# Six steps instead of four made k by k at the beginning of a two-layer kernel, with W1's pieces laid out for it

## The chip, the cores and the metric

The kernel runs on one core of a Trainium2 chip. The metric is the device time of one execution in microseconds (us), the median of several runs. A core has a matrix engine (TensorE, PE in the rows, its weight loads PEld), VectorE (DVE), ScalarE (ACT), GpSimd (POOL) and SyncE (SP), which here issues most of the transfers. Each takes its instructions from its own queue, and they signal each other by semaphores.

## The reference

```python
h = gelu(einsum('bni,ih->bnh', x, W1) + b1)              # exact gelu
y = concat([h @ W2 + b2, h @ We[idx[b]] + be[idx[b]]])   # 192 shared and 64 expert columns
x1 = x + y
out = x1 + einsum('bnh,boh->bno', x1, L1[idx[b]]) + l1_bias[idx[b]]
```

x is 2 x 1024 x 256, W1 is 256 x 1024, and all is float32.

## The kernel before

Everything is transposed: features lie on the 128 partitions, tokens run along the free side. The 2048 tokens are cut into four blocks t of 512. A step s is a pair (t, j) of a block and one of eight tiles j of 128 hidden features, so there are 32 steps, numbered s = 8 t + j. There are three products:

- product a (`product_a`, and `first_steps` for the first few steps): a bank of `a_ps` gets W1's tile j times x, over two halves k of the 256 input features;
- product b (`product_b`): `y_ps`, two banks for the two halves c of the 256 output features, accumulates over the eight steps of a block;
- product c (`product_c`), once a block: `z_ps`, two banks, gets the second layer times x1.

For accuracy each operand is split into a high part (rounded to float32r) and a low part (the rest), and each product is made of three matmuls: high by high, high by low, low by high. So step s of product a is six matmuls of 512 columns (two k, three parts), and so is product b of one step (two c, three parts).

ScalarE makes the high parts of x, W1 and the weights v of product b (`split_x_hi`, `split_w1_hi`, `split_v_hi`) and two gelus per step (`gelu`, L311 for h_hi and L312 for h_full). VectorE makes all low parts (`split_x_lo` L385, `split_w1_lo` L390, `split_v_lo` L400 and L403, `split_h` L422), rounds the W1 pieces listed in `W1_BY_DVE` (`round_w1` L395), and adds biases and residuals. The order on each engine is written out by hand. `split_ahead(s)`, on both, places the splits of what is needed later behind the gelu (or `split_h`) of step s; behind step 5 stand the splits of the next block's x.

TensorE runs product b four steps (`LAG`) behind product a. Step s of product a waits until the gelu of step s - 4 has read the bank that it takes, and in a new block until that block's x_hi and x_lo are there. The beginning differs: `first_steps` makes the first `FIRST` steps k by k, that is all of them with k 0 first, then all with k 1, so that the work can begin when only half of x and W1 have arrived. Ahead of it `warm_up` runs matmuls on zeros. W1 comes in pieces `(k0, k1, j0, j1)`; `loads` gives the order in which pieces lie in memory, and `sync_program` the order in which SP issues them.

Of the kernel before, what the change touches and what calls it, by code (L numbers as in the profile page):

```python
# [24 lines left out]
ACT = mybir.ActivationFunctionType  # L25
# [4 lines left out]
A_BANKS = 4  # L30
H_SLOTS = 5
LAG = 4
FIRST = 4
WARM = 12
HALF = TOK // 2

W1_PIECES = [(0, 1, 0, 2), (0, 1, 2, FIRST), (1, 2, 0, 2), (1, 2, 2, FIRST), (0, 2, FIRST, 6), (0, 2, 6, 8)]  # L40
W1_BY_DVE = (0, 4)
V_PIECES = [(0, 2), (2, 4), (4, 8)]
WE_FIRST = 4
# [2 lines left out]
def loads(NT, KI, SH):  # L46

    x = [("x", n, hi - lo) for n, (_, _, lo, hi) in enumerate(x_pieces(NT, KI))]
    w1 = [("w1", n, (k1 - k0) * (j1 - j0) * P) for n, (k0, k1, j0, j1) in enumerate(W1_PIECES)]
    w2 = [("w2", n, (hi - lo) * SH) for n, (lo, hi) in enumerate(V_PIECES)]  # L50
    return [w1[0], x[0], x[1], w1[1], x[2]] + w1[2:5] + [w2[0], w1[5]] + w2[1:] + x[3:]


def x_pieces(NT, KI):
# [11 lines left out]
def two_layer_kernel(nc, xw, idx, b1, expert_w, expert_b, out):  # L66
# [10 lines left out]
    OC = D // P  # L77
# [23 lines left out]
    with ExitStack() as ctx:  # L101
# [35 lines left out]

        y_last = a_ps[2]

        def z_bank(c, n):  # L140

            return z_ps[c] if n == 0 else a_ps[c]
# [61 lines left out]
        def sync_program(sp):  # L204
            def load_w1(n):
                k0, k1, j0, j1 = W1_PIECES[n]
                part = piece("w1", n)
                sp.dma_start(w1_part(w1_raw, n), part.rearrange("p (k j c) -> p k j c", k=k1 - k0, j=j1 - j0))\
                    .then_inc(w1_in[n], 16)

            def load_w2(n):
                lo, hi = V_PIECES[n]
                sp.dma_start(w2_raw[:, lo:hi].rearrange("p j c -> p (j c)"),
                             piece("w2", n)).then_inc(w2_in[n], 16)

            def load_x(t, k):
                sp.dma_start(x_raw[:, t, k], piece("x", 1 + t * KI + k)).then_inc(x_in[t][k], 16)


            load_w1(0)  # L220
            sp.dma_start(x_raw[:, 0, 0, 0:HALF], piece("x", 0)).then_inc(x_first_in, 16)
            sp.dma_start(x_raw[:, 0, 0, HALF:TOK], piece("x", 1)).then_inc(x_in[0][0], 16)
            load_w1(1)
            load_x(0, 1)
            load_w1(2)
            load_w1(3)
            load_w1(4)
            load_w2(0)

            sp.wait_ge(idx_in, 16)  # L230

            def load_expert_first(b):

                e = bass.ds(sp.value_load(idx_sb[0:1, b:b + 1], min_val=0, max_val=E - 1), 1)
                sp.dma_start(ex_raw[:, b, 0:WE_FIRST * PART],
                             expert_w[e, 0:P * WE_FIRST * PART].rearrange("e (p n) -> p (e n)", p=P)).then_inc(we_in[b], 16)
                return e

            def load_expert_rest(b, e):
                sp.dma_start(ex_raw[:, b, WE_FIRST * PART:],  # L240
                             expert_w[e, P * WE_FIRST * PART:].rearrange("e (p n) -> p (e n)", p=P)).then_inc(ex_in[b], 16)
                sp.dma_start(eb_col[:, b], expert_b[e].rearrange("e p n -> p (e n)")).then_inc(eb_in[b], 16)

            first_expert = load_expert_first(0)
            load_w1(5)
            load_w2(1)
            load_w2(2)
            load_expert_rest(0, first_expert)
            for t in range(1, NT):
                for k in range(KI):  # L250
                    load_x(t, k)
                if t < B:
                    load_expert_rest(t, load_expert_first(t))
            for t in range(NT):
                for n, cols in enumerate(columns(t, NT)):
                    if t < NT - 1:
                        for c in range(OC):
                            sp.wait_ge(o_ready, out_count(t, c, n))
                            sp.dma_start(out_part(t, c, n), o_sb[:, t % 2, c, cols]).then_inc(stored[t % 2], 16)
                    else:  # L260

                        c = OC - 1
                        sp.wait_ge(o_ready, OC * t + n + 1)
                        sp.dma_start(out_part(t, c, n), o_sb[:, t % 2, c, cols]).then_inc(stored[t % 2], 16)
            for n in range(2):
                sp.wait_ge(stored[n], 16 * OC * sum(len(columns(t, NT)) for t in range(n, NT, 2)))
# [19 lines left out]
        def scalar_program(act):  # L286
# [19 lines left out]
            def gelu(s):  # L306
                act.wait_ge(a_done, s + 1)
                if s >= H_SLOTS:
                    act.wait_ge(b_done, s - H_SLOTS + 1)
                j = s % NJ  # L310
                nc.scalar.activation(h_hi[:, s % H_SLOTS], a_ps[s % A_BANKS][:], ACT.Gelu, bias=b1_col[:, j:j + 1])  # L311
                nc.scalar.activation(h_full[:, s % H_SLOTS], a_ps[s % A_BANKS][:], ACT.Gelu,  # L312
                                     bias=b1_col[:, j:j + 1]).then_inc(gelu_done, 1)

            def split_x1_hi(t, c):
                for n, cols in enumerate(columns(t, NT)):
                    act.wait_ge(x1_ready, x1_count(t, c, n))
                    if t >= 2:
# [9 lines left out]
            nc.scalar.activation(x_hi[:, 0, 0, HALF:TOK], x_raw[:, 0, 0, HALF:TOK],  # L328
                                 ACT.Copy).then_inc(x_hi_ready[0][0], 1)
            split_w1_hi(1)  # L330
            act.wait_ge(x_in[0][1], 16)
            nc.scalar.activation(x_hi[:, 0, 1, 0:HALF], x_raw[:, 0, 1, 0:HALF],  # L332
                                 ACT.Copy).then_inc(x_hi_ready[0][1], 1)
            split_w1_hi(2)
            split_w1_hi(3)
            act.wait_ge(b1_in, 16)

# [44 lines left out]
        def vector_program(dve):  # L382
# [62 lines left out]
            def residual_out(t):  # L445
# [3 lines left out]
                for n, cols in enumerate(columns(t, NT)):  # L449
                    for c in range(0 if t < NT - 1 else OC - 1, OC):  # L450
# [14 lines left out]
            nc.vector.tensor_tensor(x_lo[:, 0, 0, HALF:TOK], x_raw[:, 0, 0, HALF:TOK],  # L465
                                    x_hi[:, 0, 0, HALF:TOK].bitcast(F32), ALU.subtract).then_inc(x_lo_ready, 1)
            split_w1_lo(1)
            dve.wait_ge(x_in[0][1], 16)
            nc.vector.tensor_copy(x_hi[:, 0, 1, HALF:TOK], x_raw[:, 0, 1, HALF:TOK]).then_inc(x_hi_ready[0][1], 1)
            split_x_lo(0, 1)  # L470
            split_w1_lo(2)
            split_w1_lo(3)
            round_w1(4)
            split_w1_lo(4)
# [64 lines left out]
        def tensor_program(pe):  # L539
# [14 lines left out]
            def first_steps():  # L554

                halves = [slice(0, HALF), slice(HALF, TOK)]

                def half(j, w, x, cols):
                    nc.tensor.matmul(a_ps[j][:, cols], w[:, 0, j], x[:, 0, 0, cols], start=False, stop=False)  # L559

                wait_w1_hi(0)
                pe.wait_ge(x_first_hi, 1)
                for j in range(2):
                    half(j, w1_hi, x_hi, halves[0])
                pe.wait_ge(x_first_lo, 1)
                for j in range(2):
                    half(j, w1_hi, x_lo, halves[0])
                pe.wait_ge(x_hi_ready[0][0], 1)
                for j in range(2):
                    half(j, w1_hi, x_hi, halves[1])  # L570
                pe.wait_ge(w1_lo_ready, 1)
                for cols in halves:
                    for j in range(2):
                        half(j, w1_lo, x_hi, cols)
                pe.wait_ge(x_lo_ready, 1)
                for j in range(2):
                    half(j, w1_hi, x_lo, halves[1])
                for k in range(KI):
                    for j in range(2 if k == 0 else 0, FIRST):
                        n = w1_piece_of(k, j)  # L580
                        if j == 0:
                            pe.wait_ge(x_hi_ready[0][k], x_hi_parts(0, k))
                        wait_w1_hi(n)
                        nc.tensor.matmul(a_ps[j][:], w1_hi[:, k, j], x_hi[:, 0, k], start=(k == 0), stop=False)  # L584
                        if j == 0:
                            pe.wait_ge(x_lo_ready, k + 1)
                        nc.tensor.matmul(a_ps[j][:], w1_hi[:, k, j], x_lo[:, 0, k], start=False, stop=False)  # L587
                        pe.wait_ge(w1_lo_ready, n + 1)
                        last = nc.tensor.matmul(a_ps[j][:], w1_lo[:, k, j], x_hi[:, 0, k], start=False,  # L589
                                                stop=(k == KI - 1))  # L590
                        if k == KI - 1:
                            last.then_inc(a_done, 1)

            def product_a(s):

                t, j = divmod(s, NJ)
                pe.wait_ge(gelu_done, s - A_BANKS + 1)
                bank = a_ps[s % A_BANKS]
                for k in range(KI):
                    n = w1_piece_of(k, j)  # L600
                    if j == 0:
# [93 lines left out]

            warm_up()
            first_steps()
            for s in range(FIRST, STEPS):
                product_a(s)
                if s % NJ == LAG + 1 and s > NJ:  # L700
                    product_c(s // NJ - 1)
                if s >= LAG:
                    product_b(s - LAG, range(OC))

            for s in range(STEPS - LAG, STEPS):
                product_b(s, range(OC - 1))
# [59 lines left out]
```

## Time and profile before

| | |
|---|---|
| median of 3 runs | 107.0 us (106.92 to 107.0) |
| the profiled execution | 106.6 us |
| its span, first to last instruction | 105.3 us |
| PE busy | 102.1 us, 478 matmuls |
| ACT busy | 58.8 us |
| DVE busy | 54.8 us |
| transfers | 7.17 MB |

The profiled execution is 1.3 us longer than its span, which is what lies around the instructions. Times of rows count from the start of the span. In a row of the timeline the first number is the start, the second the duration; matmuls overlap, so the distance between the starts of two is what one costs.

### The profile page before, as it was taken

How to read it: one execution, taken by the hardware profiler on the slowest of the kernel's cores; microseconds unless marked ns; L12 is line 12 of the kernel's file. 1: busy time of each engine (PE TensorE's matmuls, PEld its weight loads, DVE VectorE, ACT ScalarE, POOL GpSimd, SP SyncE). 2: the span in 40 equal slices, each digit the busy share in tenths (PEclk: the TensorE clock that was granted, in tenths of full speed). 3: DMA queues.
4: the chain of work that ended last, by engine and by line, in shares of the span. 5: the costliest groups of instructions: out<-in, count | busy, mean ns of one | idle time of the engine just before them, and what ended most of it. 6: DMA issues, size and time to landing. Idle time of an engine off the chain costs nothing.

```text
span 105.3 us, 1310 instructions
## 1 busy us (share of the span) xinstructions
PE 102.1 (97%) x478; PEld 84.5 (80%) x478; DVE 54.8 (52%) x99; ACT 58.8 (56%) x104; POOL 1.4 (1%) x7
## 2 busy tenths in 40 slices
PE   6999999999999999999999999999999999999991
PEld 5578888888888888888888888888888888888990
DVE  0678789755589770273228652246225920127951
ACT  4258998996689652444449480444446740440431
POOL 5000000000000000000000000000000000000000
PEclk9999999999999999999999999999999999999999
DMA  2989999000000000005000000004100000002205
GB/s 81 251 255 283 281 364 369 12 6 0 0 0 3 3 0 0 6 0 199 0 0 0 0 0 0 0 0 151 54 0 0 0 0 0 0 0 103 102 0 199
DMA packets 5192, 7.17 MB, mean 68 GB/s; under 512 B 834, under 2 KB 3138, under 8 KB 5186
## 3 DMA queue, kind: packets, MB, share of 16 engines
q1 hardware_dynamic: 4864, 6.82, 19.6%
q10 hardware_dynamic: 290, 0.26, 0.7%
q8 instruction: 4, 0.07, 0.2%
q14 instruction: 2, 0.02, 0.1%
q0 software_dynamic: 32, 0.00, 0.0%
HBM read 4.99 MB, written 2.10 MB: 67 GB/s over the span
## 4 chain that ended last, share of the span: by engine, by line
PE 97%; DVE 0%; issue 0%
PE y_ps L628 13%; PE y_ps L627 13%; PE y_ps L626 13%; PE a_ps L611 12%; PE a_ps L608 12%; PE a_ps L605 12%; PE z_ps L655 3%; PE z_ps L651 3%; PE z_ps L650 3%; PE a_ps L559 2%; PE a_ps L589 1%; PE a_ps L584 1%; PE z_ps L545 1%; PE a_ps L587 1%; PE a_ps L549 1%; PE z_ps L547 1%
## 5 line engine op out<-in xcount | busy, mean ns | idle before, releaser
L422 DVE TENSOR_TENSOR h_lo<-h_full,h_hi 128x512 fp32r<-128x512 f32 x32 | 22.1, 691 | 38.6 <-ACT h_full L312 38.4
L311 ACT ACTIVATE h_hi<-a_ps,b_col 128x512 fp32r<-128x512 f32 x32 | 22.1, 692 | 33.1 <-PE a_ps L611 32.0
L626 PE MATMUL y_ps<-h_hi,v_lo 128*128 128x512 f32 x60 | 23.3, 389 | 0.0
L627 PE MATMUL y_ps<-h_hi,v_hi 128*128 128x512 f32 x60 | 23.3, 389 | 0.0
L628 PE MATMUL y_ps<-h_lo,v_hi 128*128 128x512 f32 x60 | 23.3, 389 | 0.0
L312 ACT ACTIVATE h_full<-a_ps,b_col 128x512 f32<-128x512 f32 x32 | 22.0, 688 | 0.0
L605 PE MATMUL a_ps<-x_hi,w_hi 128*128 128x512 f32 x56 | 21.8, 389 | 0.0
L608 PE MATMUL a_ps<-x_lo,w_hi 128*128 128x512 f32 x56 | 21.8, 389 | 0.0
L611 PE MATMUL a_ps<-x_hi,w_lo 128*128 128x512 f32 x56 | 21.8, 389 | 0.0
L626 PEld LDWEIGHTS y_ps<-h_hi,v_lo 128*128 128x128 f32 x60 | 11.3, 188 | 2.4
L627 PEld LDWEIGHTS y_ps<-h_hi,v_hi 128*128 128x128 f32 x60 | 11.3, 188 | 2.4
L628 PEld LDWEIGHTS y_ps<-h_lo,v_hi 128*128 128x128 f32 x60 | 11.3, 188 | 2.3
L608 PEld LDWEIGHTS a_ps<-x_lo,w_hi 128*128 128x128 f32 x56 | 10.5, 188 | 2.2
L605 PEld LDWEIGHTS a_ps<-x_hi,w_hi 128*128 128x128 f32 x56 | 10.5, 188 | 2.2
L611 PEld LDWEIGHTS a_ps<-x_hi,w_lo 128*128 128x128 f32 x56 | 10.5, 188 | 2.2
L320 ACT ACTIVATE x_hi<-x_full 128x512 fp32r<-128x512 f32 (+1 forms) x10 | 5.4, 548 | 5.8 <-DVE x_full L435 3.9
L435 DVE SCALAR_TENSOR_TENSOR x_full<-y_ps,eb_col,x_raw 128x512 f32<-128x512 f32 (+1 forms) x8 | 5.2, 684 | 3.7 <-PE y_ps L628 3.6
L441 DVE TENSOR_TENSOR x_lo<-x_full,x_hi 128x512 fp32r<-128x512 f32 (+1 forms) x8 | 4.7, 620 | 0.1
L452 DVE TENSOR_SCALAR o_sb<-z_ps,eb_col 128x512 f32<-128x512 f32 (+1 forms) x7 | 4.7, 706 | 0.1
L650 PE MATMUL z_ps<-x_hi,l_lo 128*128 128x512 f32 x12 | 4.7, 389 | 0.0
L651 PE MATMUL z_ps<-x_hi,l_hi 128*128 128x512 f32 x12 | 4.7, 389 | 0.0
L385 DVE TENSOR_TENSOR x_lo<-x_raw,x_hi 128x512 fp32r<-128x512 f32 x7 | 4.6, 685 | 0.2 <-ACT x_hi L332 0.2
(81 smaller groups left out, 87.2 us busy)
## 6 DMA issues: line engine op xcount, KB each, us to landing
x_raw<-xw SPq DMA_DIRECT2D x7, 256.0 KB, 4.9
out<-o_sb SPq DMA_DIRECT2D x6, 256.0 KB, 2.1
ex_raw<-expert_w SPq DMA_DIRECT2D x2, 384.0 KB, 5.0
w_raw<-xw SPq DMA_DIRECT2D x4, 128.0 KB, 3.0
w_raw<-xw SPq DMA_DIRECT2D x2, 256.0 KB, 4.1
w_raw<-xw SPq DMA_DIRECT2D x2, 192.0 KB, 4.0
w_raw<-xw SPq DMA_DIRECT2D x1, 384.0 KB, 4.7
x_raw<-xw SPq DMA_DIRECT2D x2, 128.0 KB, 2.3
```

Of the source, the lines that this page charges most:

```text
L311: nc.scalar.activation(h_hi[:, s % H_SLOTS], a_ps[s % A_BANKS][:], ACT.Gelu, bias=b1_col[:, j:j + 1])
L312: nc.scalar.activation(h_full[:, s % H_SLOTS], a_ps[s % A_BANKS][:], ACT.Gelu, bias=b1_col[:, j:j + 1]).then_inc(gelu_done, 1)
L320: nc.scalar.activation(x1_hi[:, t % 2, c, cols], x1_full[:, t % 2, c, cols], ACT.Copy).then_inc(x1_hi_ready, 1)
L422: nc.vector.tensor_tensor(h_lo[:, n], h_full[:, n], h_hi[:, n].bitcast(F32), ALU.subtract).then_inc(h_ready, 1)
L605: nc.tensor.matmul(bank[:], w1_hi[:, k, j], x_hi[:, t, k], start=(k == 0), stop=False)
L608: nc.tensor.matmul(bank[:], w1_hi[:, k, j], x_lo[:, t, k], start=False, stop=False)
L611: last = nc.tensor.matmul(bank[:], w1_lo[:, k, j], x_hi[:, t, k], start=False, stop=(k == KI - 1))
L626: nc.tensor.matmul(y_ps[c][:], v_lo[:, b, j, out_cols], h_hi[:, n], start=(j == 0), stop=False)
L627: nc.tensor.matmul(y_ps[c][:], v_hi[:, b, j, out_cols], h_hi[:, n], start=False, stop=False)
L628: last = nc.tensor.matmul(y_ps[c][:], v_hi[:, b, j, out_cols], h_lo[:, n], start=False, stop=(j == NJ - 1))
L650: nc.tensor.matmul(z_ps[c][:], l1_lo[:, b, k, out_cols], hi, start=(k == 0), stop=False)
L651: nc.tensor.matmul(z_ps[c][:], l1_hi[:, b, k, out_cols], hi, start=False, stop=False)
```

## The change

The steps made k by k go from four to six. Steps 4 and 5 need banks while the four of `a_ps` are taken, and get the two of `z_ps`. Product b of steps 0 and 1, which used to stand behind steps 4 and 5 of product a, now follows the first six steps. W1's pieces are cut anew: the first and the second stay, k 0 of steps 4 and 5 is a piece by itself, and k 1 of steps 2 to 5 is one piece, which VectorE rounds. The new piece is loaded and split ahead of x of k 1.

```diff
-FIRST = 4
+FIRST = 6
...
-W1_PIECES = [(0, 1, 0, 2), (0, 1, 2, FIRST), (1, 2, 0, 2), (1, 2, 2, FIRST), (0, 2, FIRST, 6), (0, 2, 6, 8)]
+W1_PIECES = [(0, 1, 0, 2), (0, 1, 2, 4), (0, 1, 4, FIRST), (1, 2, 0, 2), (1, 2, 2, FIRST), (0, 2, FIRST, 8)]
 W1_BY_DVE = (0, 4)
...
+        def a_bank(s):
+
+            return z_ps[s - A_BANKS] if A_BANKS <= s < FIRST else a_ps[s % A_BANKS]
...
             load_w1(1)
+            load_w1(2)
             load_x(0, 1)
-            load_w1(2)
             load_w1(3)
...
-                nc.scalar.activation(h_hi[:, s % H_SLOTS], a_ps[s % A_BANKS][:], ACT.Gelu, bias=b1_col[:, j:j + 1])
+                nc.scalar.activation(h_hi[:, s % H_SLOTS], a_bank(s)[:], ACT.Gelu, bias=b1_col[:, j:j + 1])
...
             split_w1_hi(1)
+            split_w1_hi(2)
             act.wait_ge(x_in[0][1], 16)
...
-            split_w1_hi(2)
             split_w1_hi(3)
...
             split_w1_lo(1)
+            split_w1_lo(2)
             dve.wait_ge(x_in[0][1], 16)
...
             split_x_lo(0, 1)
-            split_w1_lo(2)
             split_w1_lo(3)
...
-                        nc.tensor.matmul(a_ps[j][:], w1_hi[:, k, j], x_hi[:, 0, k], start=(k == 0), stop=False)
+                        nc.tensor.matmul(a_bank(j)[:], w1_hi[:, k, j], x_hi[:, 0, k], start=(k == 0), stop=False)
...
             first_steps()
+            for s in range(FIRST - LAG):
+                product_b(s, range(OC))
             for s in range(FIRST, STEPS):
                 product_a(s)
                 if s % NJ == LAG + 1 and s > NJ:
                     product_c(s // NJ - 1)
-                if s >= LAG:
-                    product_b(s - LAG, range(OC))
+                product_b(s - LAG, range(OC))
```

On TensorE, in first_steps, the matmuls from step 3 of k 0 to step 0 of k 1; the bank's number is the step's, and z_ps0 and z_ps1 are steps 4 and 5. Before:

```order
L584 MATMUL a_ps3<-x_hi,w1_hi 128x512
L587 MATMUL a_ps3<-x_lo,w1_hi 128x512
L589 MATMUL a_ps3<-x_hi,w1_lo 128x512
L584 MATMUL a_ps0<-x_hi,w1_hi 128x512
L587 MATMUL a_ps0<-x_lo,w1_hi 128x512
L589 MATMUL a_ps0<-x_hi,w1_lo 128x512
```

After:

```order
L588 MATMUL a_ps3<-x_hi,w1_hi 128x512
L591 MATMUL a_ps3<-x_lo,w1_hi 128x512
L593 MATMUL a_ps3<-x_hi,w1_lo 128x512
L588 MATMUL z_ps0<-x_hi,w1_hi 128x512
L591 MATMUL z_ps0<-x_lo,w1_hi 128x512
L593 MATMUL z_ps0<-x_hi,w1_lo 128x512
L588 MATMUL z_ps1<-x_hi,w1_hi 128x512
L591 MATMUL z_ps1<-x_lo,w1_hi 128x512
L593 MATMUL z_ps1<-x_hi,w1_lo 128x512
L588 MATMUL a_ps0<-x_hi,w1_hi 128x512
L591 MATMUL a_ps0<-x_lo,w1_hi 128x512
L593 MATMUL a_ps0<-x_hi,w1_lo 128x512
```

Six matmuls now stand between step 3 of k 0 and step 0 of k 1, whose last matmul completes step 0.

On ScalarE, from the gelus of step 4 to the first gelu of step 6, where the splits of the second block's x stand. Before:

```order
L311 ACTIVATE h_hi<-a_ps0,b1_col 128x512
L312 ACTIVATE h_full<-a_ps0,b1_col 128x512
L304 ACTIVATE l1_hi<-ex_raw 128x512
L311 ACTIVATE h_hi<-a_ps1,b1_col 128x512
L312 ACTIVATE h_full<-a_ps1,b1_col 128x512
L289 ACTIVATE x_hi<-x_raw 128x512 x2
L311 ACTIVATE h_hi<-a_ps2,b1_col 128x512
```

After:

```order
L315 ACTIVATE h_hi<-z_ps0,b1_col 128x512
L316 ACTIVATE h_full<-z_ps0,b1_col 128x512
L308 ACTIVATE l1_hi<-ex_raw 128x512
L315 ACTIVATE h_hi<-z_ps1,b1_col 128x512
L316 ACTIVATE h_full<-z_ps1,b1_col 128x512
L293 ACTIVATE x_hi<-x_raw 128x512 x2
L315 ACTIVATE h_hi<-a_ps2,b1_col 128x512
```

Nothing moves here but the banks that the gelus read; the splits of x keep their place behind step 5.

## Rows read from the trace of the kernel before

**Rows 1.** Page: busy us (share), instructions; the chain that ended last by engine.

```profile
PE 102.1 (97%) x478; PEld 84.5 (80%) x478; DVE 54.8 (52%) x99; ACT 58.8 (56%) x104; POOL 1.4 (1%) x7
...
PE 97%; DVE 0%; issue 0%
```

**Rows 2.** Timeline of PE: start us, duration us, engine, line, operation, out<-in, count.

```profile
7.09 0.40 PE L584 MATMUL a_ps<-x_hi,w_hi 128*128 128x512 f32 x1
7.32 0.40 PE L587 MATMUL a_ps<-x_lo,w_hi 128*128 128x512 f32 x1
7.57 0.50 PE L589 MATMUL a_ps<-x_hi,w_lo 128*128 128x512 f32 x1
7.91 0.40 PE L584 MATMUL a_ps<-x_hi,w_hi 128*128 128x512 f32 x1
...
10.00 0.39 PE L605 MATMUL a_ps<-x_hi,w_hi 128*128 128x512 f32 x1
...
12.73 0.39 PE L605 MATMUL a_ps<-x_hi,w_hi 128*128 128x512 f32 x1
...
15.45 0.39 PE L605 MATMUL a_ps<-x_hi,w_hi 128*128 128x512 f32 x1
```

**Rows 3.** Timeline of DVE and of PEld at the wait of 7.57.

```profile
7.09 0.42 DVE L390 TENSOR_TENSOR w_lo<-w_raw,w_hi 128x256 fp32r<-128x256 f32 x1
...
7.56 0.19 PEld L589 LDWEIGHTS a_ps<-x_hi,w_lo 128*128 128x128 f32 x1
```

**Rows 4.** Timeline of ACT; last a stretch: PE, PEld, DVE, ACT, POOL busy, PEclk, DMA, GB/s.

```profile
8.17 0.69 ACT L311 ACTIVATE h_hi<-a_ps,b_col 128x512 fp32r<-128x512 f32 x1 [1.09 <-PE a_ps L589]
...
9.94 0.69 ACT L311 ACTIVATE h_hi<-a_ps,b_col 128x512 fp32r<-128x512 f32 x1
...
17.14 0.63 ACT L304 ACTIVATE l_hi<-ex_raw 128x512 fp32r<-128x512 f32 x1 [0.30 <-DVE ex_raw L412]
...
18.82 0.63 ACT L289 ACTIVATE x_hi<-x_raw 128x512 fp32r<-128x512 f32 x1
...
8.17:19.45 11.28, 11.28 (x51) 9.32 (x50) 9.27 (x18) 10.97 (x22) 0.00 (x0) 1.00 0.90 300
```

**Rows 5.** Timeline of DVE, 18.9 to 20.9.

```profile
18.96 0.69 DVE L422 TENSOR_TENSOR h_lo<-h_full,h_hi 128x512 fp32r<-128x512 f32 x1 [0.46 <-ACT h_full L312]
19.57 0.68 DVE L385 TENSOR_TENSOR x_lo<-x_raw,x_hi 128x512 fp32r<-128x512 f32 x1
20.18 0.68 DVE L385 TENSOR_TENSOR x_lo<-x_raw,x_hi 128x512 fp32r<-128x512 f32 x1
```

**Rows 6.** Timeline of PE at step 8, the second block's first.

```profile
20.89 0.39 PE L605 MATMUL a_ps<-x_hi,w_hi 128*128 128x512 f32 x1
21.11 0.39 PE L608 MATMUL a_ps<-x_lo,w_hi 128*128 128x512 f32 x1
```

**Rows 7.** Timeline of ACT and DVE where loads are first used.

```profile
5.12 0.42 ACT L293 ACTIVATE w_hi<-w_raw 128x256 fp32r<-128x256 f32 x1 [0.75 <-DMA w_raw<-xw]
6.03 0.42 ACT L332 ACTIVATE x_hi<-x_raw 128x256 fp32r<-128x256 f32 x1 [0.49 <-DMA x_raw<-xw]
...
8.35 0.43 DVE L395 CAST w_hi<-w_raw 128x512 fp32r<-128x512 f32 x1 [0.51 <-DMA w_raw<-xw]
8.82 0.69 DVE L390 TENSOR_TENSOR w_lo<-w_raw,w_hi 128x512 fp32r<-128x512 f32 x1
```

**Rows 8.** Timeline of DVE and PEld at product b of step 0.

```profile
10.55 0.28 DVE L403 TENSOR_TENSOR v_lo<-ex_raw,v_hi 128x128 fp32r<-128x128 f32 x1
...
11.14 0.19 PEld L626 LDWEIGHTS y_ps<-h_hi,v_lo 128*128 128x128 f32 x1
```

**Rows 9.** Timeline of SP's issues; page 6: count, KB each, us to landing.

```profile
9.50 0.91 SPq L217 DMA_DIRECT2D x_raw<-xw  x2
...
x_raw<-xw SPq DMA_DIRECT2D x7, 256.0 KB, 4.9
```

More of the change, by code:

```diff
@@ L50, in loads @@
     w2 = [("w2", n, (hi - lo) * SH) for n, (lo, hi) in enumerate(V_PIECES)]
-    return [w1[0], x[0], x[1], w1[1], x[2]] + w1[2:5] + [w2[0], w1[5]] + w2[1:] + x[3:]
+    return [w1[0], x[0], x[1], w1[1], w1[2], x[2]] + w1[3:5] + [w2[0], w1[5]] + w2[1:] + x[3:]
 def x_pieces(NT, KI):
@@ L310, in gelu @@
                 j = s % NJ
-                nc.scalar.activation(h_hi[:, s % H_SLOTS], a_ps[s % A_BANKS][:], ACT.Gelu, bias=b1_col[:, j:j + 1])
-                nc.scalar.activation(h_full[:, s % H_SLOTS], a_ps[s % A_BANKS][:], ACT.Gelu,
+                nc.scalar.activation(h_hi[:, s % H_SLOTS], a_bank(s)[:], ACT.Gelu, bias=b1_col[:, j:j + 1])
+                nc.scalar.activation(h_full[:, s % H_SLOTS], a_bank(s)[:], ACT.Gelu,
                                      bias=b1_col[:, j:j + 1]).then_inc(gelu_done, 1)
@@ L583, in first_steps @@
                         wait_w1_hi(n)
-                        nc.tensor.matmul(a_ps[j][:], w1_hi[:, k, j], x_hi[:, 0, k], start=(k == 0), stop=False)
+                        nc.tensor.matmul(a_bank(j)[:], w1_hi[:, k, j], x_hi[:, 0, k], start=(k == 0), stop=False)
                         if j == 0:
                             pe.wait_ge(x_lo_ready, k + 1)
-                        nc.tensor.matmul(a_ps[j][:], w1_hi[:, k, j], x_lo[:, 0, k], start=False, stop=False)
+                        nc.tensor.matmul(a_bank(j)[:], w1_hi[:, k, j], x_lo[:, 0, k], start=False, stop=False)
                         pe.wait_ge(w1_lo_ready, n + 1)
-                        last = nc.tensor.matmul(a_ps[j][:], w1_lo[:, k, j], x_hi[:, 0, k], start=False,
+                        last = nc.tensor.matmul(a_bank(j)[:], w1_lo[:, k, j], x_hi[:, 0, k], start=False,
                                                 stop=(k == KI - 1))
@@ L597, in product_a @@
                 pe.wait_ge(gelu_done, s - A_BANKS + 1)
-                bank = a_ps[s % A_BANKS]
+                bank = a_bank(s)
                 for k in range(KI):
```

## The prediction

> **What bounds the kernel now.** I read the share of each engine, the chain that ended last and the clock first: TensorE is busy for 97% of the span, the chain lies on it for the same 97%, and a stretch from the middle shows a granted clock of 1.00, the 2.4 GHz level [rows 1, 4]. So the end is set by TensorE's own instructions, whose number does not change, and by the places where it waits. A change of their order can only move those waits. Next I read TensorE's matmuls one by one. In the first steps (k by k) nine of them take 10.00 - 7.91 = 2.09 us, 0.232 each; in the later ones twelve take 15.45 - 12.73 = 2.72 us, 0.227 each [rows 2]. One wait stands out. The matmul at 7.57 lasts 0.50 where its neighbours last 0.40, so it really started at 7.67, while 7.32 + 0.232 = 7.55 was possible: a loss of 0.12 us. It waited for the low part of W1 of k 1, which VectorE finished at 7.09 + 0.42 = 7.51; the weight load followed at 7.56, 0.05 later, and its matmul 0.11 after that [rows 2, 3]. These two steps, 0.05 and 0.11, are what I use for every wait below: a matmul must have its operand 0.16 us ahead.
>
> Then I looked for the engine that is late without stopping TensorE yet. From the first gelu at 8.17 to the end of the split of the second block's x at 18.82 + 0.63 = 19.45 ScalarE is busy for 10.97 of 11.28 us [rows 4]. It runs through a queue of gelus and splits that cannot be done before step 0 is complete, and it is the one to watch.
>
> **The change part by part.**
>
> *The order in first_steps.* The total of matmuls is the same; steps 4 and 5 of k 0 (six matmuls) now come ahead of step 0 of k 1. What this removes is the 0.12 us wait: the x of k 1 and its W1 get six matmuls, 1.39 us, more time. What it moves is the end of step 0, from the third matmul of k 1 to the same one six matmuls later: 6 x 0.232 = 1.39, less the 0.12 removed = 1.27 us. ScalarE sits idle ahead of the first gelu, waiting for just this matmul [rows 4], so gelu 0 starts at 8.17 + 1.27 = 9.44.
>
> *ScalarE's queue.* Between gelu 0 and the split of x of the second block nothing is added or removed; the rows of both kernels are the same there but for the bank read. Six gelus, the v splits, W1's last piece and the l1 split follow one another with 0.31 us of idle time in 11.28. That idle time is a wait for VectorE, which itself works from ScalarE's results, so it moves along. The end of step 1 comes at about 10.05 (the third matmul of step 1 in k 1, at 7.09 + 11 x 0.232 = 9.64, and 0.40), ahead of gelu 1 at 9.94 + 1.27, so the other steps hold nothing up. The whole queue therefore moves by 1.27 us.
>
> *VectorE behind it.* It takes x_lo of the second block's k 0 right after h_lo of step 5, at 19.57 for 0.68, and that of k 1 at 20.18 for 0.68 [rows 5]. h_lo of step 5 waited for ScalarE's gelu (0.46 us idle), so this moves by 1.27 as well: x_lo of k 0 is ready at 20.25 + 1.27 = 21.52, that of k 1 at 20.86 + 1.27 = 22.13.
>
> *Step 8 on TensorE.* It begins the second block. Its second matmul reads x_lo of k 0, and stands at 21.11 before [rows 6]; the operand was ready 0.86 ahead, of which 0.16 is needed: 0.70 us of slack. Step 8 keeps its place in TensorE's order, with 24 matmuls of steps 4 to 7 and 24 of product b ahead of it in both kernels. Afterwards the matmul can start at 21.52 + 0.16 = 21.68. That is 0.57 us later than before: 1.27 - 0.70. Without the wait TensorE would have been there at about 21.04 (below), so the row should show a wait of about 0.64. The first matmul (x_hi of k 0, ready at 19.45 + 1.27 = 20.72) costs 0.06 of it. x_lo of k 1 is needed at 21.68 + 3 x 0.227 = 22.36 and is ready at 22.13 + 0.16 = 22.29; it just makes it. After that TensorE has no more waits to give time back from, so the 0.57 stays to the end.
>
> *The gain on the way.* TensorE reaches product b of step 0 at 7.09 + 24 x 0.232 = 12.66 and step 6 at 12.66 + 12 x 0.227 = 15.38, 0.07 earlier than 15.45. This is lost at step 8, since what decides there is ScalarE.
>
> *The other waits of b.* v_lo of the first piece was ready at 10.83 for a weight load at 11.14 [rows 8]; it moves to 12.10, and the load to 12.43. The 0.31 of slack stays at 0.33: cost nothing.
>
> *W1's pieces and the queue of loads.* SP issues the new piece (k 0, steps 4 and 5) ahead of x of k 1. W1's second piece was used at 5.12 and x of k 1 (256 KB) at 6.03 [rows 7]; the new 128 KB piece lands between the two. Its high part takes ScalarE 0.42, so it is there by 6.45, its low part by 6.92, and its matmuls need them at 6.93 and 7.39. x of k 1 slips by about half of 0.91 us, to 6.49; its low part is ready near 7.65 and is wanted at 8.71 - 0.16. The piece with steps 2 to 5 of k 1 has the same bytes ahead of it as the piece it replaces, whose rounding VectorE began at 8.35 and whose low part ended at 9.51 [rows 7]; it is wanted at 10.18. All of this I cost at nothing. The cover is 0.48 us at its thinnest. Without it, lateness in the first two loads adds one for one, since it delays step 0, while lateness in the last is swallowed by the wait at step 8.
>
> *The banks.* Steps 4 and 5 use the third product's banks. Their first other user is step 13, long after, and the gelus read another bank with the same shapes. No row has a gelu from those banks; I take nothing, with 0.1 us either way as bounds.
>
> Sum: the cost is +0.57 us (0.54 if the six matmuls run at 0.227; 0.7 as upper bound with the banks' price). Against its own execution, 106.6 us with a span of 105.3, this gives a span of 105.9 and 107.2 us. The timed runs have a median of 107.0, 0.4 above it; with the middle of 0.54 and 0.57 the forecast is 107.55 us.
>
> **A rule of the skill.** ScalarE split the second block's x only at 18.82, though its loads were issued from 9.50 on and such a load takes 4.9 us to land [rows 5, 9]: the split stood behind the gelus. The Trainium skill, "TensorE: Matmul & The Clock Gate", section "Architectural detail: the array is 16x 32x32, not 1x 128x128", says that ScalarE and VectorE take their instructions strictly in order and that only TensorE may pull a weight load ahead. By that rule the split is late by 1.27 and my sum holds; without it the ready split could overtake a waiting gelu, and only the 0.07 us of gain would be left, 106.93. The trace agrees with the rule.
>
> **The rivals.**
>
> *A, the wait at step 8:* as above, 107.55. For it: the idle 1.1 us of ScalarE ahead of gelu 0 ends with TensorE's matmul, and hardly any idle time follows. Chance 0.66.
>
> *B, the wait at k 1 is larger in the timed runs.* They lie 0.4 above the profiled one. If that 0.4 is late loads at k 1, the removed wait is 0.52 and not 0.12, the shift only 0.87, and the cost 0.17: 107.2. Against it: nothing shows where the 0.4 is. In general the cost is 0.69 less the removed wait, so no difference remains from 0.69 on. Chance 0.14.
>
> *C, not slower: ScalarE catches up.* If the queue between gelu 0 and the x split gets shorter by 0.57 or more, the wait moved off k 1 is all that is left, -0.07: 106.93. For it speaks the 0.31 of idle time and that gelus last 0.70 on average in this stretch, under loads. Against it: the idle time is tied to VectorE's work on the same results, and even all of it leaves 0.26 of cost. Chance 0.10.
>
> *D, more than forecast:* the first new load or x of k 1 is late by more than its cover and step 0 ends 0.3 later still: 107.9. Against it are the 0.48 and 0.9 of cover. Chance 0.10.
>
> **How the numbers follow.** A difference under 0.2%, 0.21 us, cannot be told from none. Slower: most of A and all of D, and a little of B, 0.75. Same: most of B, half of C and the foot of A, 0.17. Faster: the rest of C and B, 0.08. The range for 8 in 10 reaches from 106.9, which takes in B and C, to 107.8, with most of A's bound; A's own range is 107.4 to 107.75.
>
> **What would show it.** Right: gelu 0 begins near 9.4; the waits list has a new one of TensorE (its weight loads) on VectorE's x_lo, some 0.6 us, at 20.9 to 21.7; ScalarE is gapless up to it; the low-part wait at k 1 is gone. Wrong: no wait at the second block's first step; gelu 0 before 9.2; a wait at product b of step 0 or at the new W1 piece.

## The result, and the profile after

The changed kernel takes 107.42 us (median of 13 runs, 106.98 to 107.97) against 107.0 us before (median of 13, 106.55 to 107.57). The ratio is 1.0046, with a 95% interval of 1.0026 to 1.0065, so it is slower by 0.49 us (0.28 to 0.70). Here and below a difference is the ratio less one, times the median before; it is not the difference of the two medians, which is 0.42 here. In a second comparison the ratio was 1.0053 (1.0030 to 1.0077), 0.57 us. The forecast was 107.55, 0.55 above the kernel before. Of twelve executions of the kernel with both remedies (below) one, in a slow state, took 173.8 us, and its ratio is over the other eleven.

The page of the changed kernel, first the span, then busy times and the chain by engine:

```profile
span 106.7 us, 1308 instructions
...
PE 103.3 (97%) x478; PEld 85.5 (80%) x478; DVE 54.8 (51%) x99; ACT 58.7 (55%) x104; POOL 1.4 (1%) x7
...
PE 86%; ACT 8%; DVE 3%; issue 1%; ACTq 0%
```

Against [rows 1] the share of TensorE is unchanged, but the chain that ended last no longer lies wholly on it: 8% of it runs over ScalarE and 3% over VectorE. The span is 1.4 us longer, more than the 0.5 of the timed runs; the reason comes below.

Who waited for whom in the changed kernel (engine, line, waited for: us in total, times, longest), from 4 to 23 us:

```profile
ACT h_hi L315 <- PE a_ps L593: 3.0, 1, 3.0
...
PEld a_ps L612 <- DVE x_lo L389: 0.6, 1, 0.6
PEld a_ps L609 <- issue: 0.4, 1, 0.4
```

ScalarE idles 3.0 us ahead of gelu 0 where it idled 1.1 [rows 4], and TensorE's weight loads have two new waits, the second without a named releaser. The timelines of the same kernel show where. First ScalarE and VectorE:

```profile
10.22 0.69 ACT L315 ACTIVATE h_hi<-a_ps,b_col 128x512 fp32r<-128x512 f32 x1 [2.95 <-PE a_ps L593]
...
20.87 1.15 ACT L293 ACTIVATE x_hi<-x_raw 128x512 fp32r<-128x512 f32 x2
...
21.01 0.69 DVE L426 TENSOR_TENSOR h_lo<-h_full,h_hi 128x512 fp32r<-128x512 f32 x1 [0.46 <-ACT h_full L316]
21.62 0.68 DVE L389 TENSOR_TENSOR x_lo<-x_raw,x_hi 128x512 fp32r<-128x512 f32 x1
```

From the start of gelu 0 to that of the x split is 20.87 - 10.22 = 10.65 us, exactly 18.82 - 8.17 of [rows 4]; to the end of x_lo it is 22.30 - 10.22 = 12.08, as 20.25 - 8.17 of [rows 4, 5]. The queue keeps its length. Then TensorE and its weight loads at step 8:

```profile
21.29 0.39 PE L632 MATMUL y_ps<-h_lo,v_hi 128*128 128x512 f32 x1
21.64 0.47 PE L609 MATMUL a_ps<-x_hi,w_hi 128*128 128x512 f32 x1
22.36 0.50 PE L612 MATMUL a_ps<-x_lo,w_hi 128*128 128x512 f32 x1 [0.25 <-DVE x_lo L389]
22.70 0.40 PE L615 MATMUL a_ps<-x_hi,w_lo 128*128 128x512 f32 x1
...
22.36 0.19 PEld L612 LDWEIGHTS a_ps<-x_lo,w_hi 128*128 128x128 f32 x1 [0.56 <-DVE x_lo L389]
```

x_lo is ready at 22.30, the weight load follows at 22.36 and the matmul really starts at 22.47 (0.50 long where 0.39 is usual). Without the wait it would have started at 21.29 + 2 x 0.227 = 21.74. TensorE loses 0.73 us there, 0.20 of it already at the matmul before (21.64, 0.47 long, so it really starts at 21.72 where 21.52 was possible). It takes 12.25 us from gelu 0 to this matmul, against 21.11 - 8.17 = 12.94 before, so step 8 absorbs 0.69 of whatever delays gelu 0.

Gelu 0 itself starts 2.05 later than in [rows 4], not 1.27. The rest lies ahead of the change, in the first twelve matmuls. The costliest groups there, one form a row (line, engine, operation, shapes, count | busy us, mean ns | idle us), first the changed kernel:

```profile
L563 PE MATMUL a_ps<-x_hi,w_lo 128*128 128x256 f32 x4 | 1.1, 415 | 0.0
```

and the kernel before:

```profile
L559 PE MATMUL a_ps<-x_hi,w_lo 128*128 128x256 f32 x4 | 0.6, 281 | 0.0
```

The same matmuls last 415 ns in one execution and 281 in the other. The twelve of them start at 3.81 and are over at 6.51 (2.70 us), against 3.97 and 5.63 (1.66 us). So the first 512-column matmul starts 0.88 us later (6.51 against 5.63), and these 0.88 of the 1.4 us between the two spans are the first matmuls. The next section shows that they vary from execution to execution in both kernels. The other 0.5 is the change.

### The profile page after: what moved, and what is told of

The parts are those of the page before. It is cut to its first block, busy times and chain, and to the rows that moved or that the text cites. A ratio compares the mean times of both kernels' runs of the same rounds, so it can differ in the third digit from the quotient of the medians.

```text
span 106.7 us, 1308 instructions
## 1 busy us (share of the span) xinstructions
PE 103.3 (97%) x478; PEld 85.5 (80%) x478; DVE 54.8 (51%) x99; ACT 58.7 (55%) x104; POOL 1.4 (1%) x7
## 2 busy tenths in 40 slices
DMA packets 5064, 7.17 MB, mean 67 GB/s; under 512 B 834, under 2 KB 2882, under 8 KB 5058
## 4 chain that ended last, share of the span: by engine, by line
PE 86%; ACT 8%; DVE 3%; issue 1%; ACTq 0%
PE y_ps L631 11%; PE y_ps L630 11%; PE y_ps L632 11%; PE a_ps L612 10%; PE a_ps L615 10%; PE a_ps L609 10%; ACT h_hi L315 3%; ACT h_full L316 3%; PE a_ps L563 3%; PE z_ps L655 3%; PE z_ps L659 3%; PE z_ps L654 3%; ACT v_hi L302 1%; PE z_ps L549 1%; PE z_ps L551 1%
## 5 line engine op out<-in xcount | busy, mean ns | idle before, releaser
L315 ACT ACTIVATE h_hi<-a_ps,b_col 128x512 fp32r<-128x512 f32 x30 | 20.8, 692 | 34.4 <-PE a_ps L615 31.5
L316 ACT ACTIVATE h_full<-a_ps,b_col 128x512 f32<-128x512 f32 x30 | 20.6, 688 | 0.0
L612 PE MATMUL a_ps<-x_lo,w_hi 128*128 128x512 f32 x52 | 20.3, 391 | 0.2 <-DVE x_lo L389 0.2
L609 PE MATMUL a_ps<-x_hi,w_hi 128*128 128x512 f32 x52 | 20.3, 391 | 0.0
L615 PE MATMUL a_ps<-x_hi,w_lo 128*128 128x512 f32 x52 | 20.2, 389 | 0.0
L612 PEld LDWEIGHTS a_ps<-x_lo,w_hi 128*128 128x128 f32 x52 | 9.8, 188 | 2.6 <-DVE x_lo L389 0.6
L609 PEld LDWEIGHTS a_ps<-x_hi,w_hi 128*128 128x128 f32 x52 | 9.8, 188 | 2.4 <-issue 0.4
L615 PEld LDWEIGHTS a_ps<-x_hi,w_lo 128*128 128x128 f32 x52 | 9.8, 188 | 2.0
```

Of the source, the lines that this page charges most:

```text
L315: nc.scalar.activation(h_hi[:, s % H_SLOTS], a_bank(s)[:], ACT.Gelu, bias=b1_col[:, j:j + 1])
L316: nc.scalar.activation(h_full[:, s % H_SLOTS], a_bank(s)[:], ACT.Gelu, bias=b1_col[:, j:j + 1]).then_inc(gelu_done, 1)
L609: nc.tensor.matmul(bank[:], w1_hi[:, k, j], x_hi[:, t, k], start=(k == 0), stop=False)
L612: nc.tensor.matmul(bank[:], w1_hi[:, k, j], x_lo[:, t, k], start=False, stop=False)
L615: last = nc.tensor.matmul(bank[:], w1_lo[:, k, j], x_hi[:, t, k], start=False, stop=(k == KI - 1))
```

## The experiments

Three theories stood against each other on the cost. **Q**: gelu 0 is late by six matmuls less the removed wait, the rigid queue of ScalarE and VectorE behind it delivers x_lo of the second block late, and TensorE waits for it at step 8. **K**: the loss lies in the first steps, in their clock or loads. **Z**: it lies in the gelus from other banks or in the new W1 pieces. A fourth, **S**, was about the spread between executions.

### The queue shortened by the l1 split

```diff
-                if s == 4:
+                if s == 6:
                     split_l1_hi(0)
...
-                if s == 4:
+                if s == 6:
                     split_l1_lo(0)
```

> The changed kernel, with the l1 split of the first batch moved on ScalarE and VectorE from behind step 4 to behind step 6. Theory Q (the queue behind gelu 0: everything up to x_lo of the second block starts late, and TensorE waits for it at step 8): the l1 split and the idle time ahead of it, about 1.0 us together, leave the queue, more than the 0.64 needed, so TensorE's wait at step 8 is gone and the time falls to 0.1 us below the kernel before. Rival K (the loss lies in the first steps, in TensorE's clock or the loads): the wait at step 8 goes but the time stays 0.4 above. Rival Z (gelus from the third product's banks or the new W1 pieces are slow): stays 0.4 above.

Measured: 106.93 us against 106.74, ratio 1.0013 (0.9988 to 1.0038), no difference from the kernel before. Step 8 on TensorE in this kernel:

```profile
20.48 0.39 PE L609 MATMUL a_ps<-x_hi,w_hi 128*128 128x512 f32 x1
20.71 0.39 PE L612 MATMUL a_ps<-x_lo,w_hi 128*128 128x512 f32 x1
```

The two stand 0.23 apart, with no wait, while banks, pieces and the order of the first steps are unchanged. The time left above the kernel before is 0.14 us (-0.13 to 0.41). I had expected 0.1 below; the interval holds both. This speaks for Q and against K and Z, which expected 0.4 above. In the trace of the kernel before no weight load waits after 8 us, so this move had nothing to gain there; it was not run on that kernel.

### The queue shortened by the first v splits

The splits of the first v piece go ahead of gelu 0, on both engines, into ScalarE's idle time.

```diff
-                if s == 0:
-                    split_v_hi(0, 0)
...
+            split_v_hi(0, 0)
             for s in range(STEPS):
...
-                if s == 0:
-                    split_v_lo(0, 0)
...
+            split_v_lo(0, 0)
```

> The changed kernel, with the splits of the first v piece moved from behind the gelu of step 0 to ahead of it, on both engines, into the idle time that ScalarE has there. Theory Q: the queue behind gelu 0 gets shorter by 0.61 us, about the size of the wait at step 8 (0.56 to 0.64), so at most 0.1 us of it is left; time within 0.1 us of the kernel before, 0.45 below the changed one. A rival that the queue's length does not matter: 0.5 above the kernel before.

Measured: 106.99 against 107.11, ratio 1.0010 (0.9982 to 1.0038). TensorE's rows at step 8:

```profile
21.04 0.39 PE L607 MATMUL a_ps<-x_hi,w_hi 128*128 128x512 f32 x1
21.27 0.46 PE L610 MATMUL a_ps<-x_lo,w_hi 128*128 128x512 f32 x1
21.57 0.39 PE L613 MATMUL a_ps<-x_hi,w_lo 128*128 128x512 f32 x1
```

That is 0.11 us above (-0.19 to 0.41). A remnant of 0.07 us is left of the wait (0.46 in place of 0.39), the "at most 0.1" that was expected. Another piece of work moved, of another kind, and the same cure.

### The suspected cost alone, in three sizes

The kernel before, TensorE untouched, with extra ScalarE copies behind step 0. The copies are no part of the computation.

```diff
                 if s == 0:
                     split_v_hi(0, 0)
+                    for k in range(2):
+                        nc.scalar.activation(o_sb[:, 0, k], x_raw[:, 0, 0], ACT.Copy)
```

With one and with four copies only their number and the part of `o_sb` that they write differ.

One copy:

> The kernel before with one such copy, 0.53 us more in ScalarE's queue. Theory Q: under the slack of 0.70, no wait at step 8 and no difference in time. In proportion it would be 0.25 us above.

Two copies:

> The kernel before, with two copies of 128x512 (no part of the computation, results unused) on ScalarE behind the splits of step 0: about 1.1 us more in the queue behind gelu 0, nothing changed on TensorE. Theory Q: TensorE waits at step 8 for x_lo, 1.1 - 0.70 = 0.4 us, and the time is 0.4 above the kernel before. Rivals K and Z: no difference.

Four copies:

> The kernel before with four copies of 128x512 (no part of the computation, results unused) on ScalarE behind step 0, 2.2 us more in its queue. Theory Q: cost is what exceeds the slack of 0.70, so 1.5 us above the kernel before. If cost were in proportion to the added work from nothing (two copies cost 0.5), it would be 1.1.

| copies | added to the queue | expected | measured, us above before | ratio (95%) |
|---|---|---|---|---|
| 1 | 0.53 | 0 | 0.13 | 1.0012 (0.9987 to 1.0037) |
| 2 | 1.05 | 0.4 | 0.53 | 1.0050 (1.0027 to 1.0072) |
| 4 | 2.19 | 1.5 | 1.56 | 1.0146 (1.0109 to 1.0184) |

Step 8 with one copy, then with two:

```profile
21.25 0.40 PE L607 MATMUL a_ps<-x_hi,w_hi 128*128 128x512 f32 x1
21.49 0.40 PE L610 MATMUL a_ps<-x_lo,w_hi 128*128 128x512 f32 x1
```

```profile
21.27 0.40 PE L607 MATMUL a_ps<-x_hi,w_hi 128*128 128x512 f32 x1
21.80 0.50 PE L610 MATMUL a_ps<-x_lo,w_hi 128*128 128x512 f32 x1
22.13 0.40 PE L613 MATMUL a_ps<-x_hi,w_lo 128*128 128x512 f32 x1
```

The four copies on ScalarE, and the first wait that they bring to TensorE:

```profile
10.04 2.19 ACT L344 ACTIVATE o_sb<-x_raw 128x512 f32<-128x512 f32 x4
...
12.56 0.39 PE L630 MATMUL y_ps<-h_lo,v_hi 128*128 128x512 f32 x1
13.43 0.50 PE L607 MATMUL a_ps<-x_hi,w_hi 128*128 128x512 f32 x1 [0.49 <-ACT h_full L312]
```

A slack of 0.7 fits all three times: it gives 0, 0.35 and 1.49. From two copies to four the queue grows by 1.14 and the time by 1.03. The times alone do not exclude a cost in proportion to the added work. In proportion to the two copies it would be 0.25 and 1.1, which fits the four badly, but 0.7 us for each us added (0.37, 0.74 and 1.53) lies inside all three intervals. The traces decide. With one copy there is no wait at step 8: the two matmuls stand 0.24 apart. With two there is one of 0.41 us: the second really starts at 21.91 (0.50 long) and could have at 21.27 + 0.227 = 21.50. So there is a slack between 0.53 and 1.05, and past it the wait is what exceeds 0.7. Two copies reproduce the loss of the change with none of its edits.

With four copies the wait is split over two places. Step 5 waits for the gelu of step 1 to free its bank: it really starts at 13.54 where 12.79 was possible, a loss of 0.75, and step 8 loses another 0.65. So that point tests the size of the queue's delay and not the order in which its waits fall.

### Five steps k by k

W1's pieces and loads of the changed kernel, but one step less made k by k.

```diff
 FIRST = 6
+K_BY_K = 5
...
-            return z_ps[s - A_BANKS] if A_BANKS <= s < FIRST else a_ps[s % A_BANKS]
+            return z_ps[s - A_BANKS] if A_BANKS <= s < K_BY_K else a_ps[s % A_BANKS]
...
-                    for j in range(2 if k == 0 else 0, FIRST):
+                    for j in range(2 if k == 0 else 0, K_BY_K):
...
-            for s in range(FIRST - LAG):
+            for s in range(K_BY_K - LAG):
...
-            for s in range(FIRST, STEPS):
+            for s in range(K_BY_K, STEPS):
```

> The changed kernel with its W1 pieces and loads, but only five steps made k by k; step 5 is an ordinary step again. Theory Q: step 0 ends three matmuls, 0.68 us, later less the removed wait of 0.12, so 0.56, under the 0.70 of slack; no wait at step 8, time 0.1 us below the kernel before. Rival that the cost grows with each step made k by k: half of the loss, 0.2 us above. Rival Z: step 4 still uses a bank of the third product and the pieces are the new ones, so most of the loss stays.

Measured: 107.37 against 106.74, ratio 1.0053 (1.0023 to 1.0084), 0.57 us slower. The expectation of theory Q, as I had written it, was wrong. There is indeed no wait at step 8, but another, from the waits list and the timelines of TensorE and VectorE:

```profile
PEld y_ps L631 <- issue: 0.6, 1, 0.6
...
11.51 0.39 PE L594 MATMUL z_ps<-x_hi,w_lo 128*128 128x512 f32 x1
12.09 0.47 PE L631 MATMUL y_ps<-h_hi,v_lo 128*128 128x512 f32 x1 [0.19 <-DVE v_lo L408]
...
11.66 0.28 DVE L408 TENSOR_TENSOR v_lo<-ex_raw,v_hi 128x128 fp32r<-128x128 f32 x1
```

Product b of step 0 waits for v_lo: its matmul starts at 12.17 (0.47 long, so 0.08 later than its row says) and could have at 11.51 + 0.227 = 11.74, a loss of 0.43. The rest of the 0.57 is within its interval (0.25 to 0.90). In the kernel before this place has 0.31 us of slack [rows 8]. With six steps k by k, product b of step 0 moves back by six matmuls together with step 0's end, and keeps its slack; with five, step 0's end moves by three matmuls and product b of step 0 by none, since 30 matmuls stand ahead of it as before. I had forgotten that this wait has its own place. So the same late queue is caught at an earlier place. The third rival, that most of the loss stays, forecast the time but not this mechanism, and the cures above exclude its own (banks and pieces).

### W1's pieces and loads alone

As above with `K_BY_K = 4`: TensorE has the order of the kernel before, and the loads and splits are the new ones.

> The changed kernel's W1 pieces, loads and splits alone; TensorE's order is that of the kernel before (four steps k by k). Theory Q: x of k 1 lands some 0.45 us later, so TensorE waits about 0.5 us at the beginning of k 1 in place of 0.12, gelu 0 moves by as much, which is within the slack at step 8; time 0.3 to 0.45 above the kernel before. If the pieces cost nothing by themselves: no difference.

Measured: 107.27 against 106.74, ratio 1.0047 (1.0024 to 1.0069), 0.50 us slower. TensorE at the beginning of k 1:

```profile
6.88 0.39 PE L594 MATMUL a_ps<-x_hi,w_lo 128*128 128x512 f32 x1
7.62 0.47 PE L589 MATMUL a_ps<-x_hi,w_hi 128*128 128x512 f32 x1 [0.35 <-ACT w_hi L298]
7.93 0.50 PE L592 MATMUL a_ps<-x_lo,w_hi 128*128 128x512 f32 x1
8.27 0.50 PE L594 MATMUL a_ps<-x_hi,w_lo 128*128 128x512 f32 x1
```

x of k 1 now comes behind the new piece. Its high part on ScalarE is ready only at 7.16, against 6.03 + 0.42 = 6.45 in [rows 7], and three matmuls wait in a row where one did in [rows 2]. The third really starts at 8.38 where 6.88 + 3 x 0.227 = 7.56 was possible, 0.82 later. Gelu 0 starts 3.15 us after the first 512-column matmul (8.87 - 5.72), against 8.17 - 5.63 = 2.54 before: 0.61 more, under the slack of 0.7, and step 8 has no wait. The new pieces and loads thus cost 0.5 us by themselves (0.26 to 0.74), a little more than the 0.3 to 0.45 expected. With the six steps that cover them TensorE has no wait at k 1. The two parts of the change only work together.

### Both kernels once more

> The changed kernel once more. Theory S (the spread of 1 us between executions is the pace of the first twelve matmuls of 256 columns, not the change): its profile differs from the first one in that pace, and the span by about as much; less the pace, the span is 0.5 above that of the kernel before. The median is 0.4 to 0.6 above the kernel before.

> The kernel before once more, with its profile. Theory S (the spread between executions is the pace of the first twelve matmuls of 256 columns): where these take longer than the 1.66 us of the first profile, the span is longer by less than that difference, since late data at k 1 is then in time; all later stretches are the same.

The changed kernel: 107.52 us, the ratio given above. The kernel before: 106.74, against 106.89 for the same kernel beside it, 0.9982 (0.9950 to 1.0014), a measure of what such a comparison resolves. Times from the timelines of TensorE, in us:

| profile | first 256-column matmul | the twelve take | first 512-column matmul | span | span less that |
|---|---|---|---|---|---|
| before | 3.97 | 1.66 | 5.63 | 105.3 | 99.7 |
| before again | 3.82 | 2.01 | 5.83 | 105.5 | 99.7 |
| changed | 3.81 | 2.70 | 6.51 | 106.7 | 100.2 |
| changed again | 3.81 | 2.27 | 6.08 | 106.2 | 100.1 |
| l1 split later | 3.83 | 1.67 | 5.50 | 104.9 | 99.4 |
| v splits ahead | 3.73 | 2.32 | 6.05 | 105.5 | 99.5 |
| both remedies | 3.86 | 1.66 | 5.52 | 104.9 | 99.4 |
| before, with one copy | 3.77 | 2.50 | 6.27 | 105.7 | 99.4 |

The twelve matmuls vary by 1 us, whichever the kernel. The last column, what follows them, repeats within 0.1 us in the two kernels that were profiled twice, and puts the change at 0.4 to 0.5 us by itself. It is not the same in every execution, though. In the profile with one copy, which added no wait at step 8, the first matmuls were slow, the matmuls at k 1 had no wait, and what follows took 99.4, 0.3 less than in the two profiles of the kernel before. Against that the change costs 0.7, and the two remedies, also 0.3 below the two profiles, are level with it: what they leave of the change is the removed waits and nothing more. Theory S holds, with a limit: data may arrive late too, and part of the 2.01, 2.27 and 2.32 is a wait for x (0.3, 0.2 and 0.4 us in their waits lists).

### Both remedies together

> The changed kernel with both remedies: the first v splits ahead of the gelu of step 0, and the l1 split behind step 6. Theory Q: no wait at step 8, with 1 us to spare; what is left of the change is the 0.1 to 0.2 us of waits it removed in the first steps: 0.1 to 0.2% below the kernel before, which may not be told from no difference. Rival Z (banks or pieces cost something themselves): above the kernel before.

The edits are the two shown above. Measured: 106.66 against 106.89, ratio 0.9984 (0.9955 to 1.0012). That is the 0.1 to 0.2% below that was expected, and as expected it cannot be told from no difference. Its TensorE timeline has no wait from the first 512-column matmul up to and including step 8.

## Why the prediction was right

*The shift of gelu 0.* Expected 1.27 us, from six matmuls at 0.232 less 0.12 of removed wait. In the changed kernel the matmuls of that stretch stand 0.227 apart, so six cost 1.36. The removed wait was 0.12 in the first profile and 0.15 in its repeat, where the two last matmuls of step 0 wait. In an execution whose first twelve matmuls are slow it can be nothing, as in the profile with one copy, since late data is then in time. Measured on the pair of profiles the shift is 2.05, of which 0.88 lies ahead of the first 512-column matmul; the remaining 1.17 is 1.36 less 0.19. That is the 0.12 and a second small wait of 0.07 that I had left out. It stands in the kernel before at the first 512-column matmul, which really starts at 5.71:

```profile
5.63 0.47 PE L584 MATMUL a_ps<-x_hi,w_hi 128*128 128x512 f32 x1
5.93 0.39 PE L587 MATMUL a_ps<-x_lo,w_hi 128*128 128x512 f32 x1
...
5.59 0.19 PEld L584 LDWEIGHTS a_ps<-x_hi,w_hi 128*128 128x128 f32 x1
```

Its weight load followed the high part of W1's second piece, ready at 5.12 + 0.42 = 5.54 [rows 7]. The change leaves that piece in its place, and the repeat has no such wait, so the 0.07 belongs to this pair of executions and not to the change.

*The queue.* 10.65 us to the x split and 12.08 to x_lo, in both kernels to 0.01. The prediction called all of it work that cannot be done before step 0 is complete. That holds for the gelus only: the first v splits merely stood behind gelu 0 in the program, and the experiment that moved them ahead of it took the wait away.

*The slack of 0.70.* Measured 0.69 from the rows; the three sizes of added work agree with 0.7.

*The wait at step 8.* Expected 0.64, measured 0.73 in the changed kernel's profile. The 0.09 more is TensorE's quicker pace, which only brings it to the wait earlier. It fell on the named matmul for the named operand, and that of k 1 was just in time. The share of the matmul before was mis-sized, 0.20 in place of 0.06. Its x_hi was ready at 20.87 + 0.63 (the first of the two splits) = 21.50 and it started 0.22 later, not 0.16; since x_lo decides, this changed nothing in the sum.

*Product b of step 0.* It has no wait in the changed kernel, as said; the experiment with five steps shows how near this was.

*Loads and banks at nothing.* No wait at the new piece or at the long one. x of k 1 slipped more than the half of 0.91 us that I gave it, by 0.76 on average. Its split began at 6.51 in the first profile, as forecast (6.49), but between 6.37 and 7.17 in the seven profiles with the new loads, against 5.72 to 6.20 in the five with the old ones. The cover of 0.9 us held that. The cures bring the time back with pieces and banks in place, and so bound what these cost at what the measurement resolves.

*The size.* 0.55 expected; 0.49 (0.28 to 0.70) and 0.57 (0.32 to 0.82) measured. I had worked out the 0.55 on one profiled execution and added it to the median of the timed ones. That held because the cost depends little on the pace: it is 1.36 - 0.69 = 0.67 where no wait is removed and 0.52 where 0.15 is. That the 0.12 of one profile would stand for most executions I could not know, and to that part the closeness of 0.55 is luck.

*The rivals.* B supposed that the 0.4 us between the profiled execution and the timed ones was late loads at k 1. The cost measured over all runs, 0.5 and not 0.2, speaks against it, and where the profiles of one kernel differ they differ in the stretch of the first matmuls, ahead of k 1. Run by run it was not traced. C, that ScalarE catches up, is excluded by the 10.65 of both kernels. D's late loads were not seen.

*What I read wrongly.* The profile after was to show gelu 0 near 9.4, and it showed 10.22, because I took the start of the kernel as fixed. It did no harm to the difference, but who had compared the two spans, 1.4 us apart, would have put the loss at three times its size.

The Trainium skill, "TensorE: Matmul & The Clock Gate", section "Architectural detail: the array is 16x 32x32, not 1x 128x128", says that ScalarE and VectorE take their instructions strictly first in, first out. These traces agree with it: ScalarE made the x split in its place behind the gelus of step 5 in each of the kernels, and only work moved in the program brought it forward.

## What to carry to other kernels

Delaying the first result of a stage to cover a wait of 0.1 to 0.2 us was paid here on the engines that queue behind that result. Before such a reordering, follow the queue from the delayed result to its last consumer and compare its slack (here 0.7 us) with the shift (here 1.2 to 1.3). When a queue is late, the first place with too little slack shows the wait, and it changes with the order; check each consumer's place, and move work that isn't urgent (here the l1 or the first v split) behind the urgent consumer or into the idle time ahead. Before comparing two spans, subtract the stretch ahead of the change, if it can vary by itself.

## What the runs showed of the hardware

The first real matmuls ran at one of two paces, changing at a moment that differs between executions: twelve of 256 columns took between 1.66 and 2.70 us over the eight profiles of the table. In the slowest each starts 0.215 us after the last, in the fastest 0.12. The stretch of the slow pace in the changed kernel (PE, PEld, DVE, ACT, POOL busy, then the granted clock, DMA share, GB/s):

```profile
3.81:6.51 2.70, 2.70 (x14) 2.70 (x14) 1.84 (x5) 1.17 (x3) 0.00 (x0) 1.00 1.00 281
```

The granted clock reads 1.00, the 2.4 GHz level, but 256 columns in 0.215 us are 1.19 columns per ns. The later matmuls stream 512 in 0.227 us, 2.26 per ns. If a column takes one tick, these are near the 1.2 and the 2.4 GHz level. So the durations point to the low level in a stretch for which the granted clock shows the high one; that it was the clock is inferred. TensorE had been running warm-up matmuls on zeros since 0.8 us with little idle time. The load on the transfers does not tell the two paces apart: with both remedies the twelve took 1.66 us at a DMA share of 0.96, and with five steps k by k 2.65 us at 0.95.

The Trainium skill, "TensorE: Matmul & The Clock Gate", sections "What you observe" and "Seeing it yourself", says that a kernel's first matmuls run at about half speed, that the moment of change moves by some 500 ns either way from run to run, and warns that the trace's clock events are unreliable; the spread of 1 us between executions of one kernel and these rows agree with it. That this spread is all of the clock is not shown, since the start of the first matmul (3.64 to 3.97 over all profiles) and late loads add to it.
